# Attention block on one core: scores as 64-row matmuls of two query tiles at a time

### What is the reference?

```python
h = _group_norm(x, norm_w, norm_b)
qkv = jnp.einsum('nchw,oc->nohw', h, qkv_w) + qkv_b[None, :, None, None]
q, k, v = jnp.split(qkv, 3, axis=1)          # each to (N, 8, 64, 1024)
attn = jnp.einsum('nhds,nhdt->nhst', q, k) * 64 ** -0.5
attn = jax.nn.softmax(attn, axis=-1)
out = jnp.einsum('nhst,nhdt->nhds', attn, v).reshape(N, 512, 32, 32)
out = jnp.einsum('nchw,oc->nohw', out, proj_w) + proj_b[None, :, None, None]
return out + x
```

### What was edited?

Scores are made for two query tiles of a head at a time. Tile u of the two has its Q and K in rows 64u to 64u + 63 and its result in score buffer u. There are three products per tile (high by high, high by low, low by high) in place of two 128-row ones, which held the product of the low parts too, so twelve matmuls for two tiles in place of eight. Both exponentials must be done before the next two tiles' scores start. On ScalarE the exponentials of the next two tiles both come ahead of the evacuation of the odd tile, the second of them after that tile's transposes have read the buffer. Q is laid out by groups of two tiles; GpSimd splits it into four quarters per half, with two kept in place and two moved across the row halves by DMA.

```diff
-        Q = sb("Q", [P128, 2, 2, S], f32r)
+        Q = sb("Q", [P128, 2, 2, 2, ST // 2, P128], f32r)
+        q_hi = sb("q_hi", [P128, ST // 4, P128], f32r)
...
+                for hd, src, dst in ((0, slice(0, D), slice(D, P128)), (1, slice(D, P128), slice(0, D))):
+                    sp.dma_start(Q[dst, par, hd, 0, groups, :].bitcast(fp32), q_hi[src].bitcast(fp32)).then_inc(q_moved[half], 16)
+                    sp.dma_start(Q[dst, par, hd, 1, groups, :].bitcast(fp32), lo[src, :, 1 - hd, :]).then_inc(q_moved[half], 16)
...
-            def scores(P, par, i):
+            def scores_two(P, par, g):
...
                 for half in range(2):
-                    for hl in range(2):
-                        last = nc.tensor.matmul(ps_s[:, i % 2, half * HALF:(half + 1) * HALF],
-                                                Q[:, par, hd, t * P128:(t + 1) * P128],
-                                                K[:, par, hd, hl, half * HALF:(half + 1) * HALF],
-                                                start=(hl == 0), stop=(hl == 1))
-                last.then_inc(scores_done, 1)
+                    for j, (ql, kl) in enumerate(((0, 0), (0, 1), (1, 0))):
+                        for u in range(2):
+                            last = nc.tensor.matmul(ps_s[:, u, half * HALF:(half + 1) * HALF], Q[u * D:(u + 1) * D, par, hd, ql, g, :],
+                                                    K[u * D:(u + 1) * D, par, hd, kl, half * HALF:(half + 1) * HALF],
+                                                    start=(j == 0), stop=(j == 2))
+                last.then_inc(scores_done, 2)
...
-                    pe.wait_ge(exp_done, P * TILES + i + 1)
-                    if i + 2 < TILES:
-                        scores(P, p % 2, i + 2)
-                    elif p < PAIRS - 1 or has_next:
-                        scores(P + 1, (p + 1) % 2, i + 2 - TILES)
+                    if i % 2 == 0:
+                        pe.wait_ge(exp_done, P * TILES + i + 2)
+                        if i + 2 < TILES:
+                            scores_two(P, p % 2, i // 2 + 1)
+                        elif p < PAIRS - 1 or has_next:
+                            scores_two(P + 1, (p + 1) % 2, 0)
                     transpose_p(P, i)
...
-                    if i + 1 < TILES:
-                        exp_tile(P, p % 2, i + 1)
-                    elif p < PAIRS - 1 or has_next:
-                        exp_tile(P + 1, (p + 1) % 2, i + 1 - TILES)
+                    if i % 2 == 1 and (i + 1 < TILES or p < PAIRS - 1 or has_next):
+                        nP, npar, ni = (P, p % 2, i + 1) if i + 1 < TILES else (P + 1, (p + 1) % 2, 0)
+                        exp_tile(nP, npar, ni)
+                        act.wait_ge(ptrans_done, 2 * (P * TILES + i) + 2)
+                        exp_tile(nP, npar, ni + 1)
                     pt_hi_tile(P, i)
...
+                    for hd in range(2):
+                        stays = Q[rows[hd], par, hd, 0, groups, :]
+                        nc.gpsimd.tensor_tensor(stays, full[rows[hd], :, hd, :], ones[rows[hd]], ALU.mult)
+                        ins = nc.gpsimd.tensor_tensor(q_hi[rows[hd]], full[rows[hd], :, 1 - hd, :], ones[rows[hd]], ALU.mult)
+                    ins.then_inc(kq_hi_done, 1)
+                    pool.wait_ge(kq_hi_done, count)
+                    for hd in range(2):
+                        stays = Q[rows[hd], par, hd, 0, groups, :].bitcast(fp32)
+                        nc.gpsimd.tensor_tensor(Q[rows[hd], par, hd, 1, groups, :], full[rows[hd], :, hd, :], stays, ALU.subtract)
+                        moves = full[rows[hd], :, 1 - hd, :]
+                        ins = nc.gpsimd.tensor_tensor(moves, moves, q_hi[rows[hd]].bitcast(fp32), ALU.subtract)
+                    ins.then_inc(split_done, 1)
```

More of the change, by code:

```diff
@@ L283, in x_home, with q_tiles @@
             return (x_t[:, 0, :], x_t[:, 1, :], U[:, PAIRS - 1, :], R[:])[k]
+        def q_tiles(half):
+            return kq32[:, half, :].rearrange("p (g u s) -> p g u s", u=2, s=P128)
         def stat_tile(use):
@@ L344, in move_q @@
                 sp.wait_ge(split_done, P * 4 + 3 + half)
-                cols = slice(half * HALF, (half + 1) * HALF)
-                sp.dma_start(Q[D:P128, par, 0, cols].bitcast(fp32), kq32[0:D, half, :]).then_inc(q_moved[half], 16)
-                sp.dma_start(Q[0:D, par, 1, cols].bitcast(fp32), kq32[D:P128, half, :]).then_inc(q_moved[half], 16)
+                groups = slice(half * ST // 4, (half + 1) * ST // 4)
+                lo = q_tiles(half)
+                for hd, src, dst in ((0, slice(0, D), slice(D, P128)), (1, slice(D, P128), slice(0, D))):
+                    sp.dma_start(Q[dst, par, hd, 0, groups, :].bitcast(fp32), q_hi[src].bitcast(fp32)).then_inc(q_moved[half], 16)
+                    sp.dma_start(Q[dst, par, hd, 1, groups, :].bitcast(fp32), lo[src, :, 1 - hd, :]).then_inc(q_moved[half], 16)
             def spread_r(P, par):
@@ L467, in _ @@
             sp.wait_ge(v_lo_done, PAIRS * N_IMG * PIECES)
-            sp.wait_ge(q_moved[0], PAIRS * N_IMG * 32)
-            sp.wait_ge(q_moved[1], PAIRS * N_IMG * 32)
+            sp.wait_ge(q_moved[0], PAIRS * N_IMG * 64)
+            sp.wait_ge(q_moved[1], PAIRS * N_IMG * 64)
             for m in range(KT):
@@ L558, in transpose_p @@
                     last.then_inc(ptrans_done, 1)
-            def scores(P, par, i):
-                if i == 0:
+            def scores_two(P, par, g):
+                if g == 0:
                     pe.wait_ge(k_copied, (P + 1) * 64)
[L564 to L567, removed]
+                    pe.wait_ge(q_moved[0], (P + 1) * 64)
+                if g == ST // 4:
+                    pe.wait_ge(q_moved[1], (P + 1) * 64)
+                hd, g = g // (ST // 2), g % (ST // 2)
                 for half in range(2):
-                    for hl in range(2):
-                        last = nc.tensor.matmul(ps_s[:, i % 2, half * HALF:(half + 1) * HALF],
-                                                Q[:, par, hd, t * P128:(t + 1) * P128],
-                                                K[:, par, hd, hl, half * HALF:(half + 1) * HALF],
-                                                start=(hl == 0), stop=(hl == 1))
-                last.then_inc(scores_done, 1)
+                    for j, (ql, kl) in enumerate(((0, 0), (0, 1), (1, 0))):
[4 more added lines that the diff above has]
+                last.then_inc(scores_done, 2)
             def pv_group(P, par, g):
@@ L606, in _ @@
             transpose_v(0, 0)
-            scores(0, 0, 0)
+            scores_two(0, 0, 0)
             pe.wait_ge(v_lo_done, 1)
             transpose_v(0, 1)
-            scores(0, 0, 1)
             for piece in (2, 3):
@@ L699, in qkv32 @@
                 if t == 0 and not (isinstance(P, int) and P == 0):
-                    act.wait_ge(q_moved[half], P * 32)
+                    act.wait_ge(q_moved[half], P * 64)
                 if t == 2:
@@ L753, in _ @@
             v_hi(0, 0, 3)
+            exp_tile(0, 0, 1)
             def body(n, has_prev, has_next):
@@ L1032, in split_kq @@
                 rows = (slice(0, D), slice(D, P128))
-                hi = [Q[rows[hd], par, hd, cols] if t == 2 else K[rows[hd], par, hd, 0, cols] for hd in range(2)]
                 count = P * 4 + (c if c < 2 else c - 2) + 1
+                if t == 2:
+                    if half == 1:
+                        pool.wait_ge(q_moved[0], (P + 1) * 64)
+                    elif not (isinstance(P, int) and P == 0):
+                        pool.wait_ge(q_moved[1], P * 64)
+                    groups = slice(half * ST // 4, (half + 1) * ST // 4)
+                    full = q_tiles(half)
+                    ones = one[:].rearrange("p (a b) -> p a b", a=1).broadcast_to((P128, ST // 4, P128))
+                    for hd in range(2):
[10 more added lines that the diff above has]
+                    ins.then_inc(split_done, 1)
+                    pool.wait_ge(split_done, count)
+                    return
+                hi = [K[rows[hd], par, hd, 0, cols] for hd in range(2)]
                 for hd in range(2):
@@ L1040, in split_kq @@
                 for hd in range(2):
-                    lo = kq32[rows[hd], half, :] if t == 2 else K[rows[hd], par, hd, 1, cols]
-                    ins = nc.gpsimd.tensor_tensor(lo, kq32[rows[hd], half, :], hi[hd].bitcast(fp32), ALU.subtract)
+                    ins = nc.gpsimd.tensor_tensor(K[rows[hd], par, hd, 1, cols], kq32[rows[hd], half, :],
+                                                  hi[hd].bitcast(fp32), ALU.subtract)
                 ins.then_inc(split_done, 1)
```

### What does the profiler show before the change?

How to read it: one execution, slowest core, us unless ns; L and a number is a source line. 1 busy time by engine, 2 the same in 40 slices (tenths; PEclk the granted TensorE clock), 3 DMA queues, 4 the chain that set the end, 5 groups by cost and what they waited for, 6 DMA issues and landing times.

```text
span 4379.0 us, 81526 instructions
## 1 busy us (share of the span) xinstructions
PE 4322.7 (99%) x27264; PEld 3818.0 (87%) x27264; DVE 3138.6 (72%) x4544; ACT 2902.3 (66%) x5393; POOL 1658.9 (38%) x1226
## 2 busy tenths in 40 slices
PE   7999999999999999999999999999999999999999
PEld 6888888888888888888888888888888888888888
DVE  7777777677776767767777676777777767677666
ACT  5676666666666666666666666666666666666665
POOL 2343433334333333433344333443334333343331
PEclk9999999999999999999999999999999999999999
DMA  6213232332323223232232332323323232232223
GB/s 201 82 51 92 88 104 83 90 92 83 107 78 93 88 85 104 78 102 85 87 95 87 93 92 83 97 85 93 96 80 100 85 102 80 87 98 87 73 83 102
DMA packets 168207, 402.28 MB, mean 92 GB/s; under 512 B 21969, under 2 KB 31441, under 8 KB 167761
## 3 DMA queue, kind: packets, MB, share of 16 engines
q1 hardware_dynamic: 167760, 396.59, 29.8%
HBM read 253.37 MB, written 42.47 MB: 68 GB/s over the span
## 4 chain that ended last, share of the span: by engine, by line
PE 95%; DVE 3%; issue 1%; ACT 0%; DMA 0%; POOL 0%; DVEq 0%; SPq 0%; POOLq 0%
PE ps_f L503 30%; PE ps_o L587 22%; PE ps_s L570 21%; PE ps_t L557 20%; PE ps_o L547 1%; DVE pt_lo L808 1%; DVE nmax L802 0%; DVE gn_a L888 0%; DVE gn_c L890 0%; DVE gvar L886 0%; PE ps_s L653 0%; DVE gvar L884 0%; PE ps_s L503 0%; PE ps_o L594 0%; DMA R<-x 0%
## 5 line engine op out<-in xcount | busy, mean ns | idle before, releaser
L802 DVE TENSOR_REDUCE nmax<-ps_s 128x1 f32<-128x1024 f32 x1024 | 1253.1, 1224 | 1156.9 <-PE ps_s L570 1120.0
L691 ACT CAST pt_hi<-ps_t 128x512 fp32r<-128x512 f32 x2048 | 1103.6, 590 | 1307.1 <-PE ps_t L557 1305.9
L808 DVE TENSOR_TENSOR pt_lo<-ps_t,pt_hi 128x512 fp32r<-128x512 f32 x2048 | 1310.0, 681 | 8.3 <-ACT pt_hi L691 4.6
L682 ACT ACTIVATE prob<-ps_s,nmax 128x1024 f32<-128x1024 f32 x1024 | 1152.4, 1125 | 90.6 <-DVE nmax L802 60.6
L570 PE MATMUL ps_s<-K,Q 128*128 128x512 f32 x4096 | 1140.1, 400 | 7.2 <-issue 5.3
L557 PEld LDWEIGHTS ps_t<-ident,prob 128*128 128x128 f32 x8192 | 952.7, 140 | 169.4 <-DVE pt_lo L808 37.2
L557 PE MATMUL ps_t<-ident,prob 128*128 128x128 f32 x8192 | 1068.6, 273 | 16.6 <-DVE pt_lo L808 15.1
L587 PE MATMUL ps_o<-pt_hi,V 128*128 128x256 f32 x4096 | 1044.3, 293 | 3.2 <-DVE U L822 2.1
L503 PE MATMUL ps_f<-h_hi,w_ring 128*128 128x512 f32 x3024 | 1034.1, 403 | 0.8 <-issue 0.8
L587 PE MATMUL ps_o<-pt_lo,V 128*128 128x256 f32 x4096 | 1002.0, 283 | 0.0
L570 PEld LDWEIGHTS ps_s<-K,Q 128*128 128x128 f32 x4096 | 730.8, 189 | 137.1 <-issue 10.7
(11 more groups left out here) (96 smaller groups left out, 2853.4 us busy)
## 6 DMA issues: line engine op xcount, KB each, us to landing
w_ring<-w_scr SPq DMA_DIRECT2D x251, 512.0 KB, 3.6
K<-K SPq DMA_DIRECT2D x256, 256.0 KB, 3.7
x_t<-x SPq DMA_DIRECT2D x64, 512.0 KB, 4.5
Q<-kq SPq DMA_DIRECT2D x256, 128.0 KB, 2.3
R<-r_scr SPq DMA_DIRECT2D x128, 256.0 KB, 3.8
res<-x SPq DMA_DIRECT2D x120, 256.0 KB, 3.3
out<-res SPq DMA_DIRECT2D x120, 256.0 KB, 2.0
U<-x SPq DMA_DIRECT2D x16, 512.0 KB, 5.3
```

The source lines that it names most:

```text
L682: nc.scalar.activation(prob[:, i % 2, :], ps_s[:, i % 2, :], ACT.Exp, bias=nmax[:, i % 2:i % 2 + 1], accum_out=rsum[:, par, i:i + 1]).then ...
L691: nc.scalar.copy(pt_half(pt_hi, i, half), ps_t_half(half)).then_inc(pt_hi_done, 1)
L802: nc.vector.tensor_reduce(nmax[:, i % 2:i % 2 + 1], ps_s[:, i % 2, :], AX, ALU.max, negate=True).then_inc(max_done, 1)
L808: nc.vector.tensor_tensor(pt_half(pt_lo, i, half), ps_t_half(half), as32(pt_half(pt_hi, i, half)), ALU.subtract).then_inc(pt_lo_done, 1)
```

### How fast was the old version?

| | |
|---|---|
| median of three runs | 4381.75 us (4378.32 to 4383.03) |
| the profiled execution, its span | 4379.0 us |
| TensorE matmul busy | 4322.7 us, 99%, 27264 instructions |
| VectorE, ScalarE, GpSimd busy | 3138.6 us (72%), 2902.3 us (66%), 1658.9 us (38%) |
| granted TensorE clock | 1.000 |
| chain that ended last | PE 95%, DVE 3%, issue 1% |

### What was predicted before the run?

TensorE, busy for 99% of the span, was taken as the bound. Saving 0.22 us per pair, 113 us in all, less 10 us of added waits, gave 4278 us, between 4130 and 4400.

### What happened to the run time?

The kernel now needs 1.0% more time.

The changed kernel takes 4426.43 us, the median of four runs (4424.61 to 4429.5), against 4382.39 us before. The ratio is 1.0104, with an interval of 1.009 to 1.0119. The prediction was 4278 us and faster, so the outcome lies on the other side.

A forecast was written before the change was run, and what follows sets the result against it.

The forecast's parts named there:

- a gain of 113 us from scores side by side: Scores on TensorE: a pair falls from 1.92 to 1.70 us, saving 0.22 us per pair, 113 us in all.
- TensorE should rarely wait: TensorE's waits in the new order: the 6.3 us chain fits below 8.2 us, so only 10 us is added.
- The chain: Per pair: scores 1.4, maximum 1.2, two halves of pt_lo 1.4, second maximum 1.2, second exponential 1.1, about 6.3 us.
- ScalarE's other work: Slots where ScalarE has other work might make TensorE wait; 10 us was added for them.
- the assumption that no row had shown: 64-row score matmuls of different row halves run side by side on TensorE: twelve in six steps of 0.23, 1.38 us.
- the rival, matmuls one after another: Twelve 64-row matmuls in sequence take 2.76 us, 0.84 more per pair, about 4810 us; chance of slower 0.28.
- the 1.92 us counted as scores: TensorE's time per pair before, from first scores to the transposes behind: eight matmuls, about 0.23 us each.
- the 0.32 us estimated: TensorE runs empty going into and out of 64-row work, once each per pair: 0.16 us each, 0.32 us.
- Q's splitting and copies: Q's splitting and copies on GpSimd and the queues were said to lie off the path.

### Why was the prediction wrong?

The prediction saw TensorE as the bound, a gain of 113 us from scores side by side, and 10 us of new waits. The direction was wrong because of the waits.

**The main cause is the new order, which makes both tiles' next scores wait for both exponentials.** With this order alone and the old 128-row matmuls the kernel took 4477.5 us against 4382.1, 95 us more; the 64-row matmuls then gave back 51 us, which leaves the 44 us of the result. The largest part of the 95 us is one wait per image. VectorE works out the group norm's coefficients between the first and the second maximum, held up by GpSimd's split of K (4.79 us for seven small instructions). The second exponential comes late, and TensorE idles for 3.4 us in each of 15 images, some 51 us; behind 12 of the 15 waits the granted clock fell to half, mostly for 3.4 us, and then the next pair took some 9.8 us instead of 8.9. With one wait that lets the coefficients go ahead of GpSimd, the changed kernel took 4363.6 us, 63 us less. The kernel before gained only 21 us from the same edit (4361.2), since its scores run ahead tile by tile and hide most of the delay. With the edit the order alone took 4401.1 us. So 95.4 - 39.9 = 55 us of the order's cost hang on this place.

**The step that failed: "TensorE should rarely wait", with 10 us for it.** The chain was rightly put together (scores, maximum, half of an evacuation, second maximum, second exponential, 6.3 us), but compared with the usual pair alone. The prediction said that ScalarE's other work might be in the way; it was VectorE's, and its price stood in the trace of the kernel before, where the seven instructions took 4.66 us (975.66 to 980.32). The old order has a tile of slack, the new one only what a pair leaves. In place of the 10 us the order cost 95.

**The same step where a pair has no projection work.** Such pairs occur in the first and the last image. One of them took 5.63 us from scores to scores before and 6.98 us after (156.17 to 163.15), with 1.30 us of waiting for the exponential. There the chain of two tiles, some 7 us and so 0.7 more than forecast, is longer than TensorE's own work. The start is late too: TensorE reaches the second pair's transposes at 63.35 us instead of 57.33; from 45.5 to 55.7 us its granted clock was 0.50, where it was 1.00 before. With the coefficients ahead, the order still cost 40 us, and the traces put 20 us of it in the first image, 16 in the fourteen between (1.1 us each, most of it where one image passes into the next: 9.70 us for that pair instead of 8.87), and 4 in the last. At those passages TensorE sits idle with nothing in the profile that ends the wait, 16.7 us in 13 waits instead of 5.9. This part was located in the traces and not tried by a run of its own; its cause stays open where the images pass.

**The gain per pair: right in kind, three times too large.** Predicted were 0.22 us per pair, 113 us. Side by side, the assumption that no row had shown, was right: twelve matmuls took 1.59 us against 1.82 for eight, and the rival, matmuls one after another (2.76 us), did not occur. But 0.10 us of the 1.92 us counted as scores belong to the passage between kinds of matmuls: with the order alone the scores take 1.82 us and the V transposes 0.22 instead of 0.14. The sum held this against bare steps: 1.92 / 8 is 0.24, not 0.23, and eight steps of 0.23 are 1.84. And going into and out of 64-row work cost more than the 0.32 us estimated: 1.59 - 1.38 = 0.21 in the scores themselves, 0.11 in the projection work ahead of them and 0.06 in the transposes behind, 0.38 in all. In the scores it sits at the two ends: the first step and the one to the transposes take 0.33 us each, those between 0.22 to 0.24. What is left is 0.08 to 0.11 us per pair against the kernel before, about 46 us. With the coefficients ahead the 64-row form saved 37 us over the order alone, 0.07 us per pair. It pays for the rest of the order and no more: 4363.6 against 4361.2 us.

**What was off the path as predicted.** Q's splitting and copies: GpSimd's busy time rose from 1658.9 to 1730.5 us, and from 320 us on TensorE shows no wait for Q.

### What carries over to other kernels?

When a change issues work two tiles at a time, each engine's rare work (once per image, once per loop) has to be held against the new slack, not only the usual tile: 3.4 us once per image outweighed a gain of 0.1 us in every pair. Where some small instructions of VectorE take 1 us and their like 0.16 us, look which GpSimd instruction ends with them; one wait that sets their order gave 63 us here, and 21 us without the change. To price a step on TensorE, take it from a run in which it has the same neighbours, since here 0.10 us that counted as scores belonged to the passage between two kinds of matmuls.

### What did the runs show of the hardware?

- Two 64-row matmuls on the two row halves run side by side: they start 0.003 us apart, and the next two some 0.23 us later, the step of a single 128-row one. Twelve took 1.59 us. Going into and out of 64-row work cost 0.38 us per pair in all. The Trainium skill, "TensorEngine Tiling (Array Packing)", Key Properties, says that a change of tiling mode drains the engine; the extra time at the two ends fits that.
- Four of seven small VectorE instructions ended only when a GpSimd instruction did: 0.90 to 1.15 us instead of 0.16, and all seven took 0.15 to 0.17 us when GpSimd was made to wait. The three between, each started after one GpSimd instruction had ended and before the next began, were not held. The evacuation `pt_lo`, which reads one operand from PSUM, was not held: two of them took 1.28 us from 2016.02 in the changed kernel, under two GpSimd instructions from 2015.85 to 2017.98. The Trainium skill, "SBUF — State Buffer", Who interferes with whom, says that the two engines share a port pair which one of them holds for a whole instruction, and that VectorE contends with two SBUF inputs, while GpSimd reads SBUF, or in a 2-port mode. The trace agrees for `pt_lo` and for the three held instructions with two SBUF inputs; the fourth (0.90 us) has one such input, and its mode is not shown.
- After 3.4 us without a matmul the granted clock was 0.51 for 3.4 us near 1000 us, and the scores in that time took 2.76 us instead of 1.59. The clock fell behind 12 of 15 such waits in the changed kernel and behind 14 of 15 with the new order and 128-row matmuls, and where it stayed, the next pair took 8.90 us instead of some 9.8.
